# A selective scan beside expert work: C rows by broadcast transfers, B rows in two pairs of PSUM banks, gathers spread over the states

**Profile.** The page is one execution under the profiler, slowest core; times in us unless marked ns, Lnnn a source line. Parts: engine busy times, 40 slices in busy tenths (PEclk is TensorE's granted clock), DMA queues, the critical chain, the costliest instruction groups (busy, mean ns, idle before and its releaser), DMA issues. The chain is left out here.

```text
span 791.4 us, 11476 instructions
## 1 busy us (share of the span) xinstructions
PE 670.9 (85%) x3430; PEld 466.2 (59%) x3431; DVE 546.3 (69%) x846; ACT 398.3 (50%) x810; POOL 232.8 (29%) x183
## 2 busy tenths in 40 slices
PE   3889999999989925879899999999599799994665
PEld 2666777777758913335565555555447698882224
DVE  6174444444331303299999999999688899897897
ACT  1255565655523512846855566556338566663220
POOL 0012122112200043001123122315018356667880
PEclk9589999999996965989999999999889899997977
DMA  8400000000335921033657677769723455541112
GB/s 292 142 3 11 11 11 7 10 7 7 106 122 158 347 59 27 11 94 104 152 151 168 172 183 197 179 160 215 186 62 107 126 166 173 163 120 36 41 37 59
DMA packets 59801, 86.71 MB, mean 110 GB/s; under 512 B 7505, under 2 KB 35922, under 8 KB 59762
## 3 DMA queue, kind: packets, MB, share of 16 engines
q1 hardware_dynamic: 41330, 57.89, 23.8%
q0 software_dynamic: 7680, 23.08, 13.5%
q10 hardware_dynamic: 10752, 5.24, 2.2%
HBM read 54.60 MB, written 14.81 MB: 88 GB/s over the span
## 5 line engine op out<-in xcount | busy, mean ns | idle before, releaser
L1546 DVE TENSOR_REDUCE nmax<-PS 128x1 f32<-128x128 f32 (+7 forms) x128 | 95.8, 749 | 90.6 <-PE PS L987 90.5
L1015 PE MATMUL PS<-ROOM 128*128 128x512 f32 (+3 forms) x384 | 142.9, 490 | 0.5 <-ACT ROOM L671 0.5
L678 ACT ACTIVATE ROOM<-PS,nmax 128x128 f32<-128x128 f32 (+7 forms) x128 | 95.6, 747 | 76.7 <-DVE nmax L1546 74.7
L671 ACT COPY ROOM<-PS 128x512 f32<-128x512 f32 (+1 forms) x192 | 85.7, 483 | 77.5 <-PE PS L999 77.3
L999 PE MATMUL PS<-CST,ROOM 128*128 128x128 f32 x576 | 85.6, 276 | 10.8 <-ACT ROOM L671 10.8
L552 POOL DMA_DIRECT2D ROOM<-ROOM x32 | 28.5, 891 | 216.5 <-DVE ROOM L1630 214.3
L999 PEld LDWEIGHTS PS<-CST,ROOM 128*128 128x128 f32 x576 | 64.1, 141 | 39.3 <-issue 28.1
L984 PE MATMUL PS<-LATER 128*128 128x512 f32 (+2 forms) x192 | 76.7, 509 | 8.6 <-ACT ROOM L678 6.2
L1015 PEld LDWEIGHTS PS<-ROOM 128*128 128x128 f32 x384 | 65.1, 192 | 28.6 <-issue 25.3
L1622 DVE TENSOR_TENSOR_SCAN ROOM<-ROOM 128x1024 f32<-128x1024 f32 x32 | 72.7, 2271 | 0.5 <-ACT ROOM L710 0.2
L517 POOL DMA_INDIRECT rows_in<-XN,slot x48 | 65.2, 1359 | 21.9 <-issue 13.3
(11 more groups left out here) (176 smaller groups left out, 1244.6 us busy)
## 6 DMA issues: line engine op xcount, KB each, us to landing
ROOM<-bc_rows SPq DMA_DIRECT2D x32, 512.0 KB, 4.1
ROOM<-ROOM POOLq DMA_DIRECT2D x32, 512.0 KB, 5.8
LATER<-in_w SPq DMA_DIRECT2D x48, 256.0 KB, 2.9
ROOM<-in_w SPq DMA_DIRECT2D x32, 321.0 KB, 3.8
rows_in<-zero SPq DMA_DIRECT2D x20, 256.0 KB, 3.1
LATER<-rows_in SPq DMA_DIRECT2D x24, 128.0 KB, 2.6
rows_out<-ROOM ACTq DMA_DIRECT2D x24, 128.0 KB, 1.9
ROOM<-rows_in SPq DMA_DIRECT2D x8, 256.0 KB, 4.1
```

Of the source, the lines that this page charges most:

```text
L671: nc.scalar.copy(dst, src).then_inc(s_ed, 1)
L678: nc.scalar.activation(PR[:, s, 0:nk], sc[:, 0:nk], ACT.Exp, bias=nmax[:, i % 4:i % 4 + 1], accum_out=rsum[:, i:i + 1]).then_inc(s_ex, 1)
L1015: r = mm(PS[:, 6, lo:BANK], V[:, j, :], PT[:, 4 * group + j, lo:BANK], start=j == 0, stop=True, skip_group_check=True)
L1546: nc.vector.tensor_reduce(nmax[:, i % 4:i % 4 + 1], sc[:, 0:(i + 1) * P], AX_X, ALU.max, negate=True).then_inc(s_nm, 1)
```

**Timings so far.**

| | us |
|---|---|
| median of 3 runs | 794.63 (794.22 to 801.12) |
| the profiled execution | 793.37, span 791.4 |
| PE busy | 670.9 (85%) |
| DVE busy | 546.3 (69%) |
| ACT busy | 398.3 (50%) |
| POOL busy | 232.8 (29%) |
| 660 to 680 us of the span | PE 19.09, DVE 18.17 busy; granted clock 1.00; 167 GB/s |
| 720 to 740 us of the span | PE 12.20, DVE 13.48, POOL 16.74 busy; granted clock 0.78; 41 GB/s |

**Reference program.**

```python
delta = softplus(u @ W_delta + b_delta)
Bm = u @ W_B; Cm = u @ W_C; A = -exp(A_log)
def step(h, inp):
    d_t, B_t, C_t, u_t = inp
    dA = exp(d_t[..., None] * A)
    h = dA * h + d_t[..., None] * B_t[:, None, :] * u_t[..., None]
    y_t = einsum('bdn,bn->bd', h, C_t)
    return h, y_t
y = scan(step) + u * D_param
x = x + (y * silu(res)) @ W_out + experts_top2(xn)
```

**Modification.** The C rows of the second scan no longer go through TensorE. ScalarE copies the B and C rows out of PSUM, SyncE stores the C rows in 16 new rows of the buffer in device memory, and then issues one broadcast load per state into one of two SBUF tiles (`CS`), between the loads of the expert pairs. VectorE and GpSimd read C from there, and ScalarE's copy of half a C row is gone. The B rows alternate between banks 0, 1 and banks 2, 3, and TensorE spreads the row of the next state at the start of a step. Seven of the 32 gathers are put beside states 5 to 9; the others come after the quarter of their state, at most five in each.

```diff
@@ SyncE, second_expert_loads
-                with sp.Fori(1, PAIRS // 2) as r:
+                for p in (2, 3):
+                    rows(p, p % 2)
+                    first_matrices(p, p % 2)
+                sp.wait_ge(s_bcc, 2)
+                sp.dma_start(bcd[32:48, :], DU1[STATE:32, 0, :]).then_inc(s_bcd, 16)
+                sp.wait_ge(s_bcd, 32)
+                sp.wait_ge(s_xhc, 2 * STATE)
+
+                def c_row(n, s):
+                    if n >= 2:
+                        sp.wait_ge(s_hc, 2 * n - 2)
+                    if n >= SHARED + 2:
+                        sp.wait_ge(s_hp, n - 1 - SHARED)
+                    sp.dma_start(CS[:, s, :], bcd[32 + n:33 + n, :].broadcast_to([P, T])).then_inc(s_xcl[s], 16)
+
+                def two_pairs(n):
                     for s in range(2):
-                        rows(2 * r + s, s)
-                        first_matrices(2 * r + s, s)
+                        rows(AHEAD + 2 * n + s, s)
+                        first_matrices(AHEAD + 2 * n + s, s)
+
+                c_row(0, 0)
+                c_row(1, 1)
+                half = (PAIRS - AHEAD) // 2
+                two_pairs(0)
+                for n in range(1, half):
+                    two_pairs(n)
+                    c_row(n + 1, (n + 1) % 2)
                 sp.wait_ge(s_eid, 3)
                 sp.wait_ge(s_sc[2], 16 * TB * MOE[2][1])
...
+                for n in range(half, LATE):
+                    two_pairs(n)
+                    c_row(n + 1, (n + 1) % 2)
+                for n in range(LATE + 1, STATE - 1):
+                    c_row(n, n % 2)
+                c_row(STATE - 1, 1)
@@ GpSimd
-            def quarter(n, late=None):
+            def quarter(n):
 
                 pool.wait_ge(s_sn, 2 * n + 2)
-                if late is None:
-                    pool.wait_ge(s_ya, 2 * n)
-                else:
-                    pool.wait_ge(s_yp, late)
-                pool.wait_ge(s_cc, n + 1 - SHARED)
-                nc.gpsimd.tensor_tensor(HC[:, 1, BANK:T], HS[:, 1, BANK:T], c_half, ALU.mult).then_inc(s_hp, 1)
+                pool.wait_ge(s_hc, 2 * n + 1)
+                pool.wait_ge(*((s_ya, 2 * n) if n <= LATE else (s_yp, 2 * (n - LATE))))
+                nc.gpsimd.tensor_tensor(HC[:, 1, BANK:T], HS[:, 1, BANK:T], CS[:, n % 2, BANK:T], ALU.mult).then_inc(s_hp, 1)
...
+            for n in range(LATE):
+                if n >= SHARED:
+                    quarter(n)
+                add(n, 0)
+                if n > (PAIRS - AHEAD) // 2:
+                    gathers(2 - n % 2)
+                add(n, 1)
+            for n in range(LATE, STATE):
+                quarter(n)
+                gathers(min(5, len(rows)))
@@ ScalarE
             inner(1)
             pair_in(2, 0)
+            act.wait_ge(s_bp, 2)
+            nc.scalar.copy(DU1[0:32, 0, :], PS[0:32, 0:2, :].rearrange("p a n -> p (a n)")).then_inc(s_bcc, 1)
             step_sizes(1)
@@ TensorE
-            def spread_b(n, free=True):
-                if free:
-                    pe.wait_ge(s_sn, 2 * n)
-                spread_row(0, n).then_inc(s_b, 1)
+            def spread_b(n, s):
+                if not (isinstance(n, int) and n < 2):
+                    pe.wait_ge(s_sn, 2 * n - 2)
+                spread_row(2 * s, n).then_inc(s_b, 1)
...
-            with pe.Fori(SHARED + 1, LATE - 1) as n:
-                spread_c(n)
-                expert_step(AHEAD + 2 * n, 0, n + AHEAD // 2 + 1)
-                expert_step(AHEAD + 2 * n + 1, 1, n + AHEAD // 2 + 1, lambda: spread_b(n + 1))
...
+            def two_steps(n, par):
+                spread_b(n + 1, 1 - par)
                 expert_step(AHEAD + 2 * n, 0, AHEAD // 2 + n + 1)
...
+                expert_step(AHEAD + 2 * n + 1, 1, AHEAD // 2 + n + 1)
@@ VectorE, state
+                spread = PS[:, 2 * par:2 * par + 2, :].rearrange("p a n -> p (a n)")
...
-                dve.wait_ge(s_c, n + 1)
-                if shared:
-                    dve.wait_ge(s_cc, n + 1 - SHARED)
+                dve.wait_ge(s_xcl[par], c_loaded)
...
-                    spread = PS[:, 2:4, :].rearrange("p a n -> p (a n)")
-                    tt(HC[:, c, 0:w], HS[:, c, 0:w], spread[:, 0:w], ALU.mult).then_inc(s_hc, 1)
+                    tt(HC[:, c, 0:w], HS[:, c, 0:w], CS[:, par, 0:w], ALU.mult).then_inc(s_hc, 1)
```

More of the change, by code:

```diff
@@ L194, in build @@
         MX1 = Q1[:, 0:BANK].rearrange("p (i n) -> p i n", n=D)
-        c_half = Q1[:, BANK:T]
         MXT1 = room(51 * KB, [4, P])
@@ L288, in build @@
         s_b = sem("b_spread")
-        s_c = sem("c_spread")
         s_dA = sem("decay_ready")
@@ L293, in build @@
         s_hc = sem("state_c_ready")
-        s_cc = sem("c_copied")
         s_hp = sem("state_c_last_quarter_ready")
@@ L407, in attention_loads_second @@
                 sp.wait_ge(s_bcc, 1)
-                sp.dma_start(bcd[:, :], DU0[0:32, 0, :]).then_inc(s_bcd, 16)
+                sp.dma_start(bcd[0:32, :], DU0[0:32, 0, :]).then_inc(s_bcd, 16)
                 sp.wait_ge(s_bcd, 16)
@@ L486, in second_expert_loads @@
                 second_matrices((3, 4))
-                with sp.Fori(1, PAIRS // 2) as r:
-                    for s in range(2):
-                        rows(2 * r + s, s)
-                        first_matrices(2 * r + s, s)
+                for p in (2, 3):
[12 more added lines that the diff above has]
+                def two_pairs(n):
+                    for s in range(2):
+                        rows(AHEAD + 2 * n + s, s)
[7 more added lines that the diff above has]
+                    c_row(n + 1, (n + 1) % 2)
                 sp.wait_ge(s_eid, 3)
                 sp.wait_ge(s_sc[2], 16 * TB * MOE[2][1])
[L493 to L496, removed]
+                for n in range(half, LATE):
[4 more added lines that the diff above has]
+                c_row(STATE - 1, 1)
             attention_loads_first()
@@ L523, in gather @@
                 nc.gpsimd.indirect_dma_start(
-                    out=dst, out_offset=None, in_=ys[m > 0][:, :],
+                    out=dst, out_offset=None, in_=ys[0][:, :] if m == 0 else ys[1][0:m * TILES[1] * P, :],
                     in_offset=bass.IndirectOffsetOnAxis(ap=slot[m][:, k, u:u + 1], axis=0)).then_inc(s, 16)
@@ L578, in _, with add @@
             scatter(2, range(TB, NT))
-            def quarter(n, late=None):
+            def quarter(n):
                 pool.wait_ge(s_sn, 2 * n + 2)
-                if late is None:
-                    pool.wait_ge(s_ya, 2 * n)
-                else:
-                    pool.wait_ge(s_yp, late)
-                pool.wait_ge(s_cc, n + 1 - SHARED)
-                nc.gpsimd.tensor_tensor(HC[:, 1, BANK:T], HS[:, 1, BANK:T], c_half, ALU.mult).then_inc(s_hp, 1)
[L590 to L593, removed]
+                pool.wait_ge(s_hc, 2 * n + 1)
+                pool.wait_ge(*((s_ya, 2 * n) if n <= LATE else (s_yp, 2 * (n - LATE))))
+                nc.gpsimd.tensor_tensor(HC[:, 1, BANK:T], HS[:, 1, BANK:T], CS[:, n % 2, BANK:T], ALU.mult).then_inc(s_hp, 1)
+            def add(n, c):
+                pool.wait_ge(s_hc, 2 * n + c + 1)
+                if c and n >= SHARED:
                     pool.wait_ge(s_hp, n + 1 - SHARED)
-                pool.wait_ge(s_hc, 2 * n + c + 1)
-                if not first:
+                if n:
                     pool.wait_ge(s_ya, 2 * n + c - 1)
@@ L600, in add, with gathers @@
                 nc.gpsimd.tensor_tensor(YA1[:, c, :], YA1[:, c, :], HC[:, c, :], ALU.add).then_inc(s_ya, 1)
[L602 to L608, removed]
             rows = [(q, k, t) for q in range(4) for k in range(2) for t in range(4)]
-            each = -(-len(rows) // (STATE - LATE))
-            for n in range(LATE, STATE):
-                for q, k, t in rows[each * (n - LATE):each * (n - LATE + 1)]:
+            def gathers(number):
+                for _ in range(number):
+                    q, k, t = rows.pop(0)
                     if k == 0 and t == 0 and q % 2 == 0:
@@ L617, in _ @@
                     gather(1 + q // 2, k, 4 * q + t, G1b[q // 2][:, 8 * (q % 2) + 4 * k + t, :], s_g1[q])
-                quarter(n, 2 * (n - LATE) if n > LATE else None)
+            pool.wait_ge(s_yi, 4)
+            for n in range(LATE):
[8 more added lines that the diff above has]
+                gathers(min(5, len(rows)))
         @block.scalar
@@ L832, in decay @@
                                          scale=a_sc[:, c, bass.ds(n, 1)]).then_inc(s_dA, 1)
-            def copy_c(n, free=True):
-                act.wait_ge(s_c, n + 1)
-                if free:
-                    act.wait_ge(s_hp, n - SHARED)
-                nc.scalar.copy(c_half, bank(3)).then_inc(s_cc, 1)
             attention_first()
@@ L878, in two_steps @@
                 expert_step(AHEAD + 2 * n + 1, 1, 8 * AHEAD + 16 * n)
[L880 to L886, removed]
+            two_steps(0)
+            with act.Fori(1, LATE - 1) as n:
                 decay(n, True)
-                copy_c(n)
```

(81 more changed lines are left out.)

**Effect.** Run time went up by 0.77%.

The changed kernel takes 802.47 us (median of 20 runs, 796.23 to 807.42), the kernel before in the same rounds 795.37 us (20 runs, 790.18 to 801.12). The ratio is 1.0077, with a 95% interval of 1.005 to 1.0104: slower by 0.8%. The profiled execution has a span of 801.2 us, against 791.4 before.

A forecast was written before the change was run, and what follows sets the result against it. TensorE's ring was taken to set the paired states, about 12 us later over eight steps; state 11 starts at 727, plus 44.5 gives 771.6, 2.8 us earlier than 774.4, less some 1 us given back. Forecast 792 us, between 777 and 804.

The forecast's parts named there:

- the likeliest case (within 1%): Whole kernel: time within 1% of the kernel before, chance 0.42, against 0.38 for faster and 0.20 for slower.
- TensorE's ring: Paired states of the second scan: rows, latency and half a step go from 9.4 to 10.9 us, about 12 us over eight steps.
- a free path for the rows: Paired states: if the rows pass beside the C broadcast, the ring stays near 9.2 us and the kernel takes 779 us.
- State 11 starts when TensorE's last pair is out: Second scan: state 11 can start only about 11.5 us after TensorE's last step begins, at 727 us.
- Five late states at 8.9 us: From state 11 on: 44.5 us instead of 54.3, with seven gathers done earlier and the quarter ahead of the others.
- What the gathers gain: Late states: the new gather order ends VectorE's 4.57 us wait in state 11; five states take 44.5 us instead of 54.3.
- ScalarE's copy and a lower clock: ScalarE's new copy of the B and C rows and a lower granted clock in longer steps give back some 1 us.
- The strongest way to slower: Paired states: broadcast holds rows 3 us or more, clock falls in idle gaps, ring 12.5 us, kernel 806; slower by over 1%: 0.20.

**Why the prediction was wrong.**

The forecast was 792 us, slightly faster; measured were 802.47 us against 795.37 (ratio 1.0077, 1.005 to 1.0104). The range, up to 804, held the time, and so did the likeliest case (within 1%), but the direction was missed, and a cost of the size that decided it was not among the terms.

The sum that gave the forecast has 155.7 us for the sixteen states of the second scan, from 615.9 to 771.6 of the span. Before the change they took 158.5 us, after it 161.5. Of the 5.8 us between forecast and measurement 3.0 lie ahead of state 11 and 2.9 in the last five states. Another 6.7 us of the profiled execution lie ahead of state 0, where the forecast had nothing.

**The main cause.** The change is two changes of opposite sign. The new order of the gathers, made alone in the kernel before, takes the kernel to 781.6 us (ratio 0.981). The rest, C rows by broadcast into SBUF, gives back all of it and more, by two costs that the runs separate:

1. *VectorE and GpSimd shut each other out.* VectorE's multiplication by C read one operand from PSUM; now both lie in SBUF. In the traces an instruction of that kind and GpSimd's adds and quarter multiplications take turns: a scan with both operands in SBUF, due under GpSimd's work, took up to 3.99 us instead of 2.28, two multiplications due while an add began took 4.03 instead of 1.79, and a gather begun under either took 1.75 to 2.79 instead of 0.95. Before, only the first scan of each state was of that kind, and beside the expert work GpSimd's adds lay beside the instructions that read PSUM. (In the late states it happened before the change too: one first scan took 4.02 us there.) With VectorE's operand put back into PSUM, and of all else only TensorE's wait ahead of its next spread fitted to that, states 10 to 15 took 51.0 us instead of 57.8.
2. *The expert rows come late.* The 512 KB broadcast goes out directly ahead of the rows of the next even pair. TensorE went on 4.0 us after their issue instead of 2.7, and the paired step took 10.2 us instead of 9.4. Once, in state 7, TensorE's granted clock fell to 0.50 after 2.02 us of this idle time, and that state took 11.98 us.

In the paired states the two act as alternatives: the longer one sets the step. These states took 103.6 us in the changed kernel. Moving only the broadcast behind the rows left 103.4 us, moving only VectorE's operand back to PSUM left 108.7 us (with two stretches of half clock), and both together gave 96.8 us. The kernel with both took 0.987 of the kernel before, where the changed kernel takes 1.0077.

The Trainium skill, on the page "SBUF — State Buffer", section "Who interferes with whom", states that a VectorE instruction with two SBUF inputs contends with a GpSimd instruction that reads SBUF, that one with at most one SBUF input outside the two-port modes doesn't, and that the loser blocks for the whole instruction. The runs here agree: under an add of 2.37 us the two multiplications took 4.03 us with both operands in SBUF, against 1.79 us with one in PSUM.

**Step by step.**

- *TensorE's ring (issue of the next even pair's rows, their transfer, half a step of work) sets the step beside the expert pairs.* Right for the changed kernel. The sum gave 10.9 us, measured were 10.2 us: the rows took 1.3 us longer from issue to TensorE (4.0 instead of 2.7), close to the 1.5 set down for the transfer, but they were issued 1.8 us after the step's start, where it had been 2.1. Over eight steps 12 us were forecast; states 2 to 9 lost 10.3 us, and 1.7 of these are the half clock in state 7.
- *Its cure would be a free path for the rows* (the lower side of the forecast: a ring near 9.2 us and 779 us). Wrong as it stood. With the broadcast moved behind the rows the kernel took 797.1 us, and states 0 to 9 stayed at 103.4 us, because the shut-out of VectorE by GpSimd came next. There the first scans took 3.4 us, and the multiplications up to 4.03. The forecast never asked what GpSimd did during VectorE's instructions.
- *State 11 starts when TensorE's last pair is out, 111 us after state 0.* It started 114.1 us after it. TensorE's last matmul of the pairs ended at 727.25, 104.7 us after state 0's start, and wasn't what held it; state 10 took 10.45 us, with a first scan of 3.41 and multiplications of 2.76 us under GpSimd's work.
- *Five late states at 8.9 us, 44.5 us in all, once the gathers lie behind the quarter.* This is the term that failed. They took 47.4 us (736.65 to 784.02), the last three 10.07 us each, the same as before the change (10.1 to 10.3), because VectorE's first scans and GpSimd's quarters and gathers held each other up. Nearly all that the late states gained is the one long state: state 11 took 8.36 us instead of 15.16. The term took VectorE's instruction times from the kernel before as fixed, though the diff changed where an operand lies. With the gathers reordered alone the same five states took 41.9 us (720.8 to 762.7), and in the changed kernel with VectorE's operand back in PSUM 41.8.
- *What the gathers gain.* Right in kind, too small in size: states 11 to 15 took 54.3 us before, 44.5 were forecast, and 41.9 us were measured with that part alone.
- *ScalarE's copy and a lower clock cost some 1 us.* The copy held VectorE 1.05 us at 600.14, but that was made up again: its next wait for ScalarE was 2.01 us instead of 3.16. The clock's mean hides what it did: 0.97 over the paired states against 0.96 before, but before, all of the low clock lay in state 0 (0.69), and after the change states 0, 6 and 7 had 0.81, 0.97 and 0.89. The half clock in state 7 cost 1.7 us. Over the late states the clock rose, 0.88 against 0.81.
- *The strongest way to slower* named the rows held for 3 us and a clock falling in the idle gaps, 806 us. Half of it came true: the rows were late by 1.3 us, and the clock fell after one of the gaps (after another gap of the same 2.02 us, at 712.97, it stayed at 1.00). That the time came near 806 is luck all the same, as the shut-out of VectorE and GpSimd was not among the rivals.

**What stays open.** The two profiled executions differ by 6.7 us at the start of state 0, and 6.9 us of that are there before 340 us, in code that the change doesn't touch. State 0 started at 614.1 to 617.6 us in four variants of the changed kernel and at 623.6 us in the one whose C transfers were cut to 4 KB, against 615.9 before. So most of this varies between executions. The paired states vary too: the same code took 103.6 us in one execution and 108.3 in another, with more of it at half clock. The clear share of the changed code is 2.9 us in the traces (8.1 lost, 5.2 gained), and the medians differ by 7.1 us. With a start at 615.9 the changed kernel's profiled states would end in a span of 794.6 us, and the shortest of its 20 runs had 794.4. So the usual run loses more than the 2.9 us, by a later start or by more time at half clock, and the traces don't tell how much by which. Nor was it tried why TensorE's wait for rows grew from 1.4 us to 2.0 in states 6 to 8.

**What to carry to other kernels.**

When a change moves an operand of VectorE from PSUM to SBUF, look at GpSimd's timeline under that instruction: two multiplications took 1.79 us from either place while GpSimd left them alone, and up to 4.03 from SBUF beside GpSimd's add. The lost time stands inside the instruction's own duration and not in the idle time before it. Put a large prefetch behind the small load that an engine waits for, not ahead of it. And when a diff has parts of different sign, build each part alone: here one part alone was worth 2% and the whole lost 0.8%. And read the granted clock state by state: a mean of 0.97 hid three microseconds at 0.50.

**What was not expected of the hardware.**

- GpSimd's gathers, which read their offsets from a tile and issue indirect transfers, are held too: 0.95 us when free, 2.79 us when begun under VectorE's scan with two SBUF operands, 1.75 us when begun under the multiplication with two. A gather that was already running did not always hold the scan: with the gathers reordered alone one ran from 739.83 to 740.78, and the scan of 739.87 took its 2.28 us. What part of a gather collides stays open.
- It works in both directions. GpSimd's quarter of 512 columns takes 1.27 us when free and 1.61 us when it begins while the multiplication still runs; a scan due while the quarter or an add runs ends some 2.2 us after it, as if it started there.
- Two limits of similar size in one ring (late rows at 10.2 us, the shut-out at 9.8 us and more) gave single-edit runs that moved the stage by 0.2 us and by nothing that helps (103.4 and 108.7 us against 103.6), while both edits together took off 6.8 us. The 108.7 us hold two stretches of half clock, so each of these single executions is uncertain by some microseconds; the ratios of the medians (1.0022, 1.0039 and, with both, 0.987 against 1.0077) say the same.
